# Sums, output projection and norm of the first half of the tokens moved into the last pair of heads; the second half's x1 turned one down product later

### What does this kernel compute?

```python
def latent_attention(x):                      # 16 heads of 64
    h = layernorm(x) * ln_scale + ln_bias
    q, k, v = up(h @ w_down_q.T), up(h @ w_down_kv.T), up(h @ w_down_kv.T)   # per head
    s = rope(q) @ rope(k).T / 8
    return softmax(s) @ v @ w_out.T + x

def experts(x):                               # 8 experts of 64, top 2 of 4 groups, then top 2
    scores = sigmoid(x @ gate_weight.T)
    weight = normalised(top2_of_top2_groups(scores + bias, scores))
    return sum(weight[:, e] * (silu(x @ gate[e].T) * (x @ up[e].T)) @ down[e].T for e in range(8))

x1 = layernorm(x + latent_attention(x))
x2 = layernorm(x1 + experts(x1))
x3 = layernorm(x2 + causal_quadratic_attention(x2))
out = layernorm(x3 + quantised_lora_ffn(x3))  # three blocks of two linear maps
```

### What does the change do?

The output projection of the last pair's first chunk is moved from block 7 to block 6, and in blocks 5 to 7 of the last pair the sums and projections come ahead of the weighing instead of behind it. The scaling of that chunk moves from GpSimd to VectorE. The turn of the dequantised weights comes behind block 5 and their copy at block 7; the turn of y comes behind block 6, and its statistics, the added late probabilities and the norm follow on VectorE in block 7. ScalarE's loads of function tables move. In the expert stage the turn and logits of the second half's x1 stand behind the second down product instead of the first.

```diff
-LAST_OUT_AT = 7
+LAST_OUT_AT = 6
@@ gpsimd
-                        if n >= 1 - i and u == (LAST_SCALE_AT if n == LAST else SCALE_AT)[i]:
+                        if n >= 1 - i and u == (LAST_SCALE_AT if n == LAST else SCALE_AT)[i] and 2 * n + i < LAST_CHUNK:
@@ scalar
+            if b == 7 and n == LAST:
+                t.first_lane.copy_w(act)
...
+        t.first_lane.load(act, ACT.Sigmoid)
         copy_o(LAST_CHUNK)
         t.first_lane.scalar(act)
@@ vector
+        def scale(c):
+            dve.wait_ge(recip_done, 2 * (c + 1))
+            dve.wait_ge(o_copied, c + 1)
+            wait_filled(dve, "out", c - 1)
+            dve.tensor_tensor(o_norm[:], o_raw[:], recip[:], ALU.mult).then_inc(norm_done, 1)
...
             if b == 6:
                 normalise(2 * n)
+            if b == 6 and n == LAST:
+                scale(LAST_CHUNK - 1)
...
             if b == 6 and n == LAST:
+                add_y(LAST_CHUNK - 1)
                 add_late(LAST_SUMMED + 2)
             if b == 7 and n == LAST:
+                t.first_lane.stats(dve)
                 for k in range(LAST_SUMMED + 3, TT):
                     add_late(k)
+                t.first_lane.norm(dve)
...
-        add_y(LAST_CHUNK - 1)
-        t.first_lane.norm(dve)
         normalise(LAST_CHUNK)
-        dve.wait_ge(recip_done, 2 * (LAST_CHUNK + 1))
-        dve.wait_ge(o_copied, LAST_CHUNK + 1)
-        wait_filled(dve, "out", LAST_CHUNK - 1)
-        dve.tensor_tensor(o_norm[:], o_raw[:], recip[:], ALU.mult).then_inc(norm_done, 1)
+        scale(LAST_CHUNK)
         t.first_lane.rank(dve)
         add_y(LAST_CHUNK)
@@ tensor, block
+            early = n == LAST and b > BLOCKS // 2
+            if early:
+                chunk_done(n, b)
             for before in (2, 1):
                 if UNITS * n + u >= before:
                     weigh(*divmod(UNITS * n + u - before, UNITS))
-            for part, c in chunk_done_in(n, b):
-                sums(c) if part == "sum" else project_out(c)
+            if not early:
+                chunk_done(n, b)
...
                     t.first_lane.lora(pe)
-        t.first_lane.turn_y(pe)
+                if n == LAST and b == 5:
+                    t.first_lane.turn_w(pe)
+                if n == LAST and b == 6:
+                    t.first_lane.turn_y(pe)
         for u in (UNITS - 2, UNITS - 1):
             weigh(LAST, u)
         sums(LAST_CHUNK)
         t.first_lane.turn_x1(pe)
         t.first_lane.logits(pe)
         project_out(LAST_CHUNK)
-        t.first_lane.turn_w(pe)
@@ experts
-        load(ACT.Silu, 0)
         act.copy(pick[:], w["pick"][:]).then_inc(pick_ready, 1)
...
             down(i)
-            if i == 0:
+            if i == 1:
                 pe.wait_ge(x1_done, CT)
                 turn(out[1], lambda k: x1_tm[:, k]).then_inc(x1_turned, 1)
```

More of the change, by code:

```diff
@@ L1116, in scores_maxima_and_projection, with chunk_done @@
             score(n, u + 1, 1, 3)
+        def chunk_done(n, b):
+            for part, c in chunk_done_in(n, b):
+                sums(c) if part == "sum" else project_out(c)
         def block(n, b):
@@ L1297, in rank, with y_tile, stats @@
         t.rank_groups(dve, groups_ranked, 0)
+    def y_tile(k):
+        return bank[0][:, k * P:(k + 1) * P]
+    def stats(dve):
+        dve.wait_ge(y_turned, 1)
+        norm_stats(dve, ln, 0, y_tile)
     def norm(dve):
-        dve.wait_ge(y_turned, 1)
-        layer_norm(dve, ln, 0, lambda k: bank[0][:, k * P:(k + 1) * P], lambda k: x1_tm[:, k], [x1_done])
+        norm_rsqrt(dve, ln, 0)
+        norm_apply(dve, ln, y_tile, lambda k: x1_tm[:, k], [x1_done])
     def turn_x1(pe):
@@ L1320, in logits, with load, copy_w @@
         last.then_inc(logits_done, 1)
+    def load(act, function):
+        act.activation(warm[:], w["gate_w"][:, 0:1], function)
+    def copy_w(act):
+        act.wait_ge(w_turned, 1)
+        for bank_of, m in parts:
+            both = flat(t.ffn_w_t[:, m])
+            act.copy(both, bank_of[:, 0:both.shape[1]]).then_inc(w_copied, 1)
     def scalar(act):
-        act.activation(warm[:], w["gate_w"][:, 0:1], ACT.Sigmoid)
         act.wait_ge(x1_turned, 1)
@@ L1328, in scalar @@
         act.activation(t.scores[:, 0:CT].rearrange("p k e -> p (k e)"), bank[0][:, 0:CT * E], ACT.Sigmoid).then_inc(scores_ready, 1)
[L1329 to L1332, removed]
+        load(act, ACT.Silu)
     f = t.first_lane = Bag()
     f.lora, f.turn_y, f.turn_x1, f.logits, f.turn_w = lora, turn_y, turn_x1, logits, turn_w
-    f.dequantise, f.norm, f.rank, f.scalar = dequantise, norm, rank, scalar
+    f.dequantise, f.stats, f.norm, f.rank = dequantise, stats, norm, rank
+    f.load, f.copy_w, f.scalar = load, copy_w, scalar
 ITEMS = LANES * EP
@@ L1353, in experts @@
     w = t.w
-    warm = [sb(f"c_warm{i}", [P, 1]) for i in range(1, 4)]
+    warm = [sb(f"c_warm{i}", [P, 1]) for i in range(1, 3)]
     x1_tm = sb("x1_tm1", [P, CT, D])
@@ L1407, in scalar @@
         weights_to_fm(0)
-        load(ACT.Sigmoid, 1)
+        load(ACT.Sigmoid, 0)
         act.wait_ge(x1_turned, 1)
@@ L1412, in scalar @@
         act.activation(scores[:, CT:].rearrange("p k e -> p (k e)"), out[1][:, 0:CT * E], ACT.Sigmoid).then_inc(scores_ready, 1)
-        load(ACT.Silu, 2)
+        load(ACT.Silu, 1)
         for i in range(2, ITEMS):
```

### What did one profiled run look like?

One profiled execution on the slowest core, in us unless ns is written; L12 is line 12 of the kernel. 1 busy time (PEld: TensorE's weight loads), 2 busy tenths in 40 slices (PEclk: granted clock), 3 DMA queues, 4 the chain that ended last, 5 costly groups with the idle time before them and its releaser, 6 DMA issues. The chain is left out here.

```text
span 514.6 us, 8144 instructions; the slowest of 8 cores (508.4 to 514.6 us)
## 1 busy us (share of the span) xinstructions
PE 474.9 (92%) x2728; PEld 235.5 (46%) x2728; DVE 398.3 (77%) x851; ACT 319.6 (62%) x572; POOL 244.8 (48%) x160
## 2 busy tenths in 40 slices
PE   2988999999999999999999999999789979998884
PEld 1545444544444444545445445443455543333553
DVE  4578899898998898898898956656765677785566
ACT  2677775777686777767777676653441148887310
POOL 2374859769678678688597676472000000000000
PEclk9978999999999999999999999999687999997998
DMA  7421021031020020110110000000120000000000
GB/s 225 137 83 42 2 69 42 3 105 42 2 92 28 16 83 2 42 60 2 41 44 0 2 2 1 2 0 1 51 114 0 0 1 1 2 1 1 0 2 20
DMA packets 8427, 17.54 MB, mean 34 GB/s; under 512 B 2097, under 2 KB 4529, under 8 KB 8258
## 3 DMA queue, kind: packets, MB, share of 16 engines
q1 hardware_dynamic: 8386, 17.02, 9.7%
HBM read 8.30 MB, written 0.26 MB: 17 GB/s over the span
## 5 line engine op out<-in xcount | busy, mean ns | idle before, releaser
L648 ACT ACTIVATE probs<-ps_s 128x512 f32<-128x512 f32 x256 | 133.9, 618 | 18.0 <-PE ps_s L962 10.5
L973 PE MATMUL ps_o<-probs,v_tm 128*64 128x512 f32 x512 | 124.0, 605 | 0.0
L589 POOL TENSOR_TENSOR prob_sum<-prob_sum,probs 128x512 f32<-128x512 f32 x46 | 79.5, 1728 | 63.9 <-DVE prob_sum L803 61.2
L780 DVE CUSTOM_DVE_ANT_0 above<-ps_p,above 128x512 f32<-128x512 f32 x118 | 79.3, 681 | 31.5 <-PE ps_p L1010 31.3
L634 ACT ACTIVATE above<-ps_p 128x512 f32<-128x512 f32 x118 | 67.0, 599 | 53.5 <-PE ps_p L1006 52.7
L962 PE MATMUL ps_s<-q_hi,k_hi 64*128 64x512 f32 x256 | 77.8, 426 | 0.4 <-DVE shift_tm L773 0.4
L962 PE MATMUL ps_s<-q_lo,k_hi 64*128 64x512 f32 x256 | 74.5, 403 | 0.0
L590 POOL TENSOR_TENSOR prob_sum<-prob_sum,probs 128x512 f32<-128x512 f32 x46 | 72.6, 1577 | 0.0
L962 PE MATMUL ps_s<-q_hi,k_lo 64*128 64x512 f32 x256 | 64.4, 392 | 0.0
L1912 POOL TENSOR_TENSOR rest_fm<-h_fm_e,x_fm 128x256 f32<-128x256 f32 x2 | 1.4, 724 | 130.2 <-DVE h_fm_e L1941 130.2
L962 PEld LDWEIGHTS ps_s<-q_hi,k_hi 64*128 64x128 f32 x256 | 33.4, 186 | 52.4 <-issue 47.4
(11 more groups left out here) (285 smaller groups left out, 854.1 us busy)
## 6 DMA issues: line engine op xcount, KB each, us to landing
swapped<-rot SPq DMA_DIRECT2D x28, 256.0 KB, 2.4
vx<-in_vx_empty SPq DMA_DIRECT2D x1, 2048.0 KB, 7.6
x_tm<-in_x SPq DMA_DIRECT2D x2, 256.0 KB, 2.9
probs<-in_wq SPq DMA_DIRECT2D x1, 512.0 KB, 5.4
probs<-in_wk SPq DMA_DIRECT2D x1, 512.0 KB, 7.1
cos<-in_cos SPq DMA_DIRECT2D x1, 512.0 KB, 8.0
sin<-in_sin SPq DMA_DIRECT2D x1, 512.0 KB, 10.4
prob_sum<-in_wo SPq DMA_DIRECT2D x2, 256.0 KB, 10.6
```

Source lines behind the costliest of these rows:

```text
L589: pool.tensor_tensor(prob_sum[c][:, 0], prob_sum[c][:, 0], tile[:, 0], ALU.add)
L648: act.activation(probs[u % 4][:, h], score_bank(u, h), ACT.Exp, scale=DH ** -0.5).then_inc(exp_done[h], 1)
L780: dve.tensor_tensor_reduce(to, bank, to, 1.0, LOWEST, ALU.add, ALU.max, shift_tm[m % 2][:, 2 * k + h:2 * k + h + 1]).then_inc(emptied("hal ...
L973: last = pe.matmul(ps_o[own[h], :], t.v_tm[:, KEY_TILES[k]], probs[u % 4][:, h], start=(k == 0), stop=(k == TT - 1))
```

### What were the times without the change?

| | before |
|---|---|
| timed runs, us | 516.39, 527.13, 564.34 (median 527.13) |
| profiled execution: its time, us | 516.61 |
| profiled execution: span of the slowest core, us | 514.6 |
| span of the eight cores, us | 508.4 to 514.6 |
| PE busy | 474.9 us (92%) |
| DVE busy | 398.3 us (77%) |
| ACT busy | 319.6 us (62%) |
| POOL busy | 244.8 us (48%) |
| granted clock of TensorE, mean of each core | 0.963 to 0.979 |

### What was expected?

TensorE was taken to bound the hand-over, then a chain of single steps through TensorE, ScalarE and VectorE. Terms -1.4 + 0.3 - 0.5 = -1.6 us on the profiled 516.6 us gave 515 us, range 511 to 528 us.

### What happened to the run time?

The kernel needs nearly the same time, 0.49% more.

The changed kernel took 518.38 us (median of 6 runs, 517.63 to 519.06), against 515.43 and 516.39 us for the kernel before. It is slower by a ratio of 1.0049, with a 95% interval of 1.0027 to 1.0071: about 2.5 us. The other four runs of the kernel before took 527.1 to 564.3 us in a slower state of some cores that has nothing to do with the kernel, and all times and ratios here leave such runs out.

What follows compares the result with a forecast made beforehand.

Steps and rivals of the forecast that it cites:

- The hand-over would give -1.4 us: End of the first program block: output projection, turn of y and turn of the weights moved ahead, summed to -1.4 us.
- the weights' copies leave its end: End of the hand-over: copies of the turned weights no longer close it, 369.66 - 368.49 = 1.2 us.
- the norm would come 0.2 us later: Hand-over: the norm's four applications stand behind the last addition of probabilities, whose exponentials come later; 0.2 us counted.
- Filling the idle time behind the first item: Expert stage: third expert's gate and up products, freed from x1, fill TensorE's gap; at most -3.1 us, half counted, -1.55.
- The late ranking: Expert stage: second half's ranking ends 3 to 4 us later and the third hidden product waits; +1.6 to +2.1 us.
- The ranking would be partly hidden again by the wait for its weights: Expert stage: the later ranking is partly hidden by the wait for its weights, about -0.5 us.
- The strongest way to the other side: Clock falls as before, late ranking costs its full 2.1 us, 1 us more idle before the low clock: 518.3 us.
- The 93% for "within 2%": Whole kernel: chances of 3% faster by over 2%, 93% within 2%, 4% slower by over 2%.

### Why was the prediction wrong?

The main cause of the measured outcome lies in the expert stage behind the hand-over (the last 31 us of the first program block), and it has two parts. With x1 of the second half one down product later, the third Silu and hidden product end up behind x1's copy, the Sigmoid, a table load and the ranking: at full clock the stage takes 37.94 to 38.04 us instead of 35.72, 2.2 to 2.3 us more. And TensorE's granted clock is at the lower of its two levels (1.2 instead of 2.4 GHz) at the start of the second block in all eight cores instead of two, at 2.3 us for each core newly hit. The mean of the expert stage rose by 3.7 us, from 37.25 to 40.93; the hand-over gave back 1.0 us. The slowest core sets the time, and before the change it was already one of the two with the low clock, so 518.4 us is only 2.5 us (0.49%) more.

The prediction was 515 us, 1.6 us faster. On the mean of the cores its terms came out like this: hand-over -1.0 us where -1.4 was forecast, the clock of the expert stage about +1.5 us (3.7 less 2.2) where it had -1.55, and the late ranking with the second half's weights +2.2 us where it had +1.85 - 0.5 = +1.35. Of the miss of 4.3 us the clock is 3.

Point by point:

- *The hand-over would give -1.4 us: 1.2 us because the weights' copies leave its end, and the norm would come 0.2 us later.* The size was near by luck, at -1.0 us on the mean of the cores. The copies' 1.2 us was read from the slowest core, whose clock was low there. In the three cores of before with a full clock the copies ended 0.2 us before y, and the hand-over went from 30.94-30.97 to 30.77 us, all of it from a norm that came 0.2 us earlier and not later. The rest of the mean came from the five cores with a low clock. With the turns and copies of the weights put back at the end of the changed kernel, the hand-over took 30.43 us at full clock, 0.3 us less. The change without the later x1, which should bring just the hand-over's gain, took 517.1 us, a ratio of 1.0019 (1.0000 to 1.0038): in the next stage the clock took 1.8 us.
- *Filling the idle time behind the first item would give half of the clock's 3.1 us, -1.55 us.* This is the step that failed. It was read from the slowest core alone, as if its low clock at 384 to 391 us were the kernel's usual state. Of the eight cores of before, four had a full clock through the whole stage, so there was little to win. Where the low clock was, it did go, but it came back in all eight cores at 390 to 394 us, behind a new wait of TensorE of 1.5 us in front of the third down product. And the prediction had no term for the clock at the block's start. With the turn of the weights gone from the end of the first block, TensorE stood idle there for up to 2.06 us (1.21 to 1.41 us before). That idle time did not start the fall, which came before it in three cores, but work in it shortened the low clock: with two spare products there the clock was at 0.98 to 1.00 at the block's start in all cores, and the stage took 38.5 instead of 40.9 us. Part of that went into a hand-over 1.4 us longer, and the kernel took 517.2 us.
- *The late ranking would cost +1.6 to +2.1 us.* The mechanism was right and the size slightly small: +2.2 to +2.3 us at full clock. It left out that ScalarE's table load and Silu, which end within 0.1 us of the ranking, are as late. Taking both out of the way removed TensorE's 1.5 us wait and, at the same first fall, brought the stage from 40.5-40.6 to 38.4-38.6 us in five cores; the three others fell once more and took 42.2 to 42.3 us.
- *The ranking would be partly hidden again by the wait for its weights, -0.5 us.* Wrong in sign: at full clock the second half's weights came 0.8 us too late for TensorE, which had not waited for them before.
- *The strongest way to the other side, 518.3 us: the clock falls as before, and the ranking costs all.* The measured time is where this sentence put it, in part by luck: it still held the hand-over's full -1.4 us, and the clock did not fall just as before but in more cores. The 93% for "within 2%" and the range of 511 to 528 us held.

On the clock the Trainium skill (page "TensorE: Matmul & The Clock Gate", section "What's actually happening") says that the monitor that gates it runs on its own and is not tied to the kernel's start, so that the same kernel meets the change at different points. The runs here agree: with the turn of the weights put back, three of six cores had a low clock at the block's start and three did not, from one program. What moves is how often it is low there: in 5 of 16 cores over the two kernels that keep the old first block, in 8 of 8 in each of the three kernels with the weights turned ahead and nothing in their place, and in 0 of 8 in both with the two products. What the monitor counts was not tested, and each of these kernels was profiled once. The mean of the eight cores' spans over all timed runs says the same without a trace: 511.6 us before (27 runs), 512.4 without the later x1 (10), 513.3 with the later x1 alone (9), 514.4 with both (6), and 513.4 (8) and 510.9 us (7) with the two products in the changed kernel and in the one without the later x1.

### What carries over to other kernels?

Before a change is costed from the trace of the slowest core, look at the granted clock of the same stretch in all cores. A low clock in that core may be its accident, and the typical core has nothing to win back; here that held for the low clock at 384 us and for the copies at the end of the first block. Work taken out of a stage's last microseconds leaves TensorE idle there, and if the next stage opens with dense products, half the clock in its first microseconds (2.3 us per core here) can cost more than the move gave (1.0 us). When a link is moved back in a cycle of three engines, follow each engine's program order behind it, table loads too, and not only the link's own consumer.

### What did the runs show of the hardware that was not expected?

The scaling of the first half's output (128x512, two inputs in SBUF) took 1.55 us when moved to VectorE, against 0.69 us for the same instruction a few microseconds later. GpSimd was adding probabilities at the time (timeline of after, GpSimd's and then VectorE's):

```profile
351.58 1.30 POOL L590 TENSOR_TENSOR prob_sum<-prob_sum,probs 128x512 f32<-128x512 f32 x1
...
351.87 1.55 DVE L765 TENSOR_TENSOR o_norm<-o_raw,recip 128x512 f32<-128x512 f32 x1
```

```profile
366.96 0.69 DVE L765 TENSOR_TENSOR o_norm<-o_raw,recip 128x512 f32<-128x512 f32 x1
```

The same scaling on GpSimd, in the kernel before:

```profile
350.10 1.28 POOL L571 TENSOR_TENSOR o_norm<-o_raw,recip 128x512 f32<-128x512 f32 x1
```

The other seven cores of after show 1.53 to 1.55 us. The addition ended at 352.88 us, and 0.69 us more is 353.57, near the scaling's end at 353.42. The Trainium skill (page "SBUF — State Buffer", section "Terms") says that VectorE and GpSimd contend for one pair of ports and that the loser is blocked for the other's whole instruction; the trace agrees in size. So the move saved GpSimd 1.28 us and cost VectorE 1.55. The projection that takes the result began at 353.86 us, 0.4 us after the scaling's end.

No idle time of TensorE between the last weighing and the third down product was longer than 2.06 us, and the clock still fell twice in every core of after: once around the start of the second block and once at 390 to 394 us.
